# Scatters that read their places from the table, from four pairs of row buffers

### What is the reference?

```python
def _L0_ffn_ref(x, gate_w, w1, w2, w3, sw1, sw2, sw3):
    t = x.reshape(-1, DIM)                      # 4096 tokens of 256
    scores = jax.nn.softmax(t @ gate_w.T, axis=-1)
    weights, indices = jax.lax.top_k(scores, TOP_K)   # 2 of 16
    y = jnp.zeros_like(t)
    for e in range(N_EXPERTS):
        w_e = jnp.sum(jnp.where(indices == e, weights, 0.0), axis=-1)
        y = y + _swiglu(t, w1[e], w3[e], w2[e]) * w_e[:, None]
    z = _swiglu(t, sw1, sw3, sw2)               # shared, 352 wide
    return (y + z).reshape(shape)
```

### What does the change do?

The scatters read their places from `places` itself, the copy and the spare operation ahead of them are gone, there are four pairs of row buffers in place of two, and the scatters are spread over 30 chunk steps in place of 33, so that some steps have two. The semaphores of the scatters are shared with those of the results that are sent later, whose counts start from what the scatters leave.

```diff
+PAIRS = 4
 EARLY = 14
...
-    places = chunks * (EARLY - SCATTERS_FROM)
+    places = chunks * (EARLY - SCATTERS_FROM - 1)
...
             place = chunks * (t - SCATTERS_FROM) + c + 1
-            while place > 0 and tile < -(-TILES * place // places):
+            while place > 0 and tile < min(TILES, -(-TILES * place // places)):
                 yield "scatter", tile, 0
                 tile += 1
...
+    SCATTERED = 32 * TILES // PAIRS
...
-        self.scattered = [k.sem(f"moe0_scattered{i}") for i in range(2)]
-        self.kept = [k.sem(f"moe0_kept{i}") for i in range(RESULTS)]
+        self.scattered = self.kept = [k.sem(f"moe0_sent{i}") for i in range(PAIRS)]
...
-        self.place = sb("moe0_place", [P, 4], U32)
-        self.pairs = sb("moe0_pairs", [P, 2, 2, ROW])
+        self.pairs = sb("moe0_pairs", [P, PAIRS, 2, ROW])
...
         if what == "scatter":          # VectorE
-            par = t % 2
-            if begun(t - 1):
-                dve.wait_ge(m.scattered[par], (t - par) * 16)
+            pair, turn = t % PAIRS, t // PAIRS
+            if turn > 0:
+                dve.wait_ge(m.scattered[pair], 32 * turn)
             for j in range(2):
-                normalise(m.pairs[:, par, j, 0:D], t)
-            v.tensor_copy(m.pairs[:, par, :, D].bitcast(U32), cols(k.pair_no, t, 2)).then_inc(m.rows_ready, 1)
+                normalise(m.pairs[:, pair, j, 0:D], t)
+            v.tensor_copy(m.pairs[:, pair, :, D].bitcast(U32), cols(k.pair_no, t, 2)).then_inc(m.rows_ready, 1)
...
-                dve.wait_ge(m.kept[r], (b - r) * 4)
+                dve.wait_ge(m.kept[r], m.SCATTERED + (b - r) * 4)
...
         if what == "scatter":          # GpSimd
-            par = t % 2
+            pair = t % PAIRS
             pool.wait_ge(m.rows_ready, t + 1)
-            chain.link(g.tensor_copy(m.place[:, 2 * par:2 * par + 2], cols(m.places, t, 2)))
-            g.tensor_tensor(k.pool_spare[:, 0:1], k.minus_half[:, 0:1], k.minus_half[:, 0:1], ALU.add)
             for j in range(2):
-                at = bass.IndirectOffsetOnAxis(m.place[:, 2 * par + j:2 * par + j + 1], 0)
-                g.indirect_dma_start(m.sorted_in, at, m.pairs[:, par, j, :], None).then_inc(m.scattered[par], 16)
+                at = bass.IndirectOffsetOnAxis(m.places[:, 2 * t + j:2 * t + j + 1], 0)
+                g.indirect_dma_start(m.sorted_in, at, m.pairs[:, pair, j, :], None).then_inc(m.scattered[pair], 16)
...
-    for par in range(2):               # SyncE, ahead of the fetches
-        sp.wait_ge(m.scattered[par], 16 * TILES)
+    for scattered in m.scattered:
+        sp.wait_ge(scattered, m.SCATTERED)
```

More of the change, by code:

```diff
@@ L536, in wait_finished @@
         for kept in self.kept:
-            eng.wait_ge(kept, 16 * SLOTS // RESULTS)
+            eng.wait_ge(kept, self.SCATTERED + 16 * SLOTS // RESULTS)
         for par, stored in enumerate(self.stored):
```

### What did one profiled run look like?

One profiled execution on the slowest core, in us unless ns is written; L12 is line 12 of the kernel. 1 busy time (PEld: TensorE's weight loads), 2 busy tenths in 40 slices (PEclk: granted clock), 3 DMA queues, 4 the chain that ended last, 5 costly groups with the idle time before them and its releaser, 6 DMA issues.

```text
span 1877.7 us, 32636 instructions
## 1 busy us (share of the span) xinstructions
PE 1791.1 (95%) x10023; PEld 1412.8 (75%) x10024; DVE 1267.9 (68%) x3640; ACT 778.2 (41%) x1579; POOL 467.0 (25%) x742
## 2 busy tenths in 40 slices
PE   8999999989979997769999999999999999999997
PEld 6566666577757775548888888888888888888886
DVE  5787777465423333677797787878878778877843
ACT  2776777632223333433334333433433433443221
POOL 2455555516844444010001001100100110110000
PEclk9999999999999998879999999999999999999999
DMA  9910000002333332510220221122022112202210
GB/s 355 228 28 1 0 0 1 1 12 96 119 96 106 106 108 88 218 59 27 91 86 23 74 90 54 37 90 85 6 90 85 55 41 91 85 6 74 74 46 12
DMA packets 92161, 138.18 MB, mean 74 GB/s; under 512 B 18564, under 2 KB 76164, under 8 KB 91524
## 3 DMA queue, kind: packets, MB, share of 16 engines
q1 hardware_dynamic: 85124, 117.83, 19.6%
q0 software_dynamic: 6912, 18.92, 2.9%
HBM read 98.51 MB, written 38.22 MB: 73 GB/s over the span
## 4 chain that ended last, share of the span: by engine, by line
PE 40%; issue 39%; DVE 9%; POOL 8%; ACT 2%; DMA 1%; DVEq 0%; POOLq 0%; ACTq 0%; SPq 0%
PE bank L620 5%; PE bank L194 5%; PE bank L641 4%; PE bank L1344 4%; POOL sorted_in L868 3%; PE bank L203 2%; PE bank L1302 2%; PE bank L1407 2%; PE bank L1350 2%; PE bank L1332 2%; PE bank L1435 1%; PE bank L631 1%; PE bank L549 1%; PE bank L1414 1%; POOL down_w L2238 1%
## 5 line engine op out<-in xcount | busy, mean ns | idle before, releaser
L194 PE MATMUL bank<-moe_xT,up_w 128*128 128x256 f32 x2304 | 546.0, 380 | 0.0
L194 PEld LDWEIGHTS bank<-moe_xT,up_w 128*128 128x128 f32 x2304 | 438.8, 191 | 59.9
L237 ACT ACTIVATE moe_silu<-bank 128x256 f32<-128x256 f32 x288 | 110.6, 384 | 567.0 <-PE bank L194 565.0
L203 PE MATMUL bank<-down_w,moe_hT 128*128 128x256 f32 x1152 | 302.5, 385 | 3.5 <-ACT moe_y L240 2.1
L203 PEld LDWEIGHTS bank<-down_w,moe_hT 128*128 128x128 f32 x1152 | 207.2, 190 | 35.3 <-issue 6.6
L1598 DVE TENSOR_REDUCE tops<-bank 128x4 f32<-128x1024 f32 (+1 forms) x96 | 117.5, 1224 | 56.1 <-PE bank L1344 54.0
L1497 ACT ACTIVATE probs<-bank 128x1024 f32<-128x1024 f32 x96 | 98.7, 1028 | 80.3 <-PE bank L1350 80.3
L336 POOL TENSOR_TENSOR moe_prstd<-moe_pmv,minus_half 128x2 f32<-128x2 f32 x16 | 12.4, 776 | 456.8 <-DVE moe_pmv L314 456.8
L304 DVE TENSOR_TENSOR moe_hT<-moe_silu,bank 128x256 f32<-128x256 f32 x256 | 107.7, 421 | 8.8
L303 DVE TENSOR_TENSOR moe_silu<-moe_silu,up_w 128x256 f32<-128x256 f32 x192 | 81.1, 422 | 44.1 <-ACT moe_silu L237 38.6
L620 PE MATMUL bank<-up_w,moe_xT 128*128 x320 | 109.5, 465 | 0.9 <-ACT moe_xT L686 0.6
(11 more groups left out here) (314 smaller groups left out, 3303.6 us busy)
## 6 DMA issues: line engine op xcount, KB each, us to landing
up_w<-comb_rows SPq DMA_DIRECT2D x32, 768.0 KB, 5.5
m<-decay_rows SPq DMA_DIRECT2D x16, 1024.0 KB, 5.0
comb_got<-results SPq DMA_DIRECT2D x16, 768.0 KB, 7.7
moe_rows<-sorted_in SPq DMA_DIRECT2D x80, 128.5 KB, 2.1
sorted_in<-zero SPq DMA_DIRECT2D x10, 1024.0 KB, 9.7
down_w<-comb_rows SPq DMA_DIRECT2D x16, 512.0 KB, 8.3
up_w<-in_up SPq DMA_DIRECT2D x2, 3168.0 KB, 15.5
up_w<-in_up SPq DMA_DIRECT2D x2, 2304.0 KB, 12.5
```

Source lines behind the costliest of these rows:

```text
L194: last = mm(k.bank[:, UP_BANK + i % 3, half * S:(half + 1) * S], m.w_up[:, c, at + half * m.inter:at + (half + 1) * m.inter], m.xT[:, par, ...
L203: last = mm(k.bank[:, SUM_BANK, j * D:(j + 1) * D], m.hT[:, i % 3, j * P:(j + 1) * P], m.w_down[:, m.expert(i), :], start=(i == 0 and j == ...
L237: nc.scalar.activation(m.silu[:, i % 3, :], k.bank[:, UP_BANK + i % 3, 0:S], ACT.Silu).then_inc(m.silu_ready, 1)
```

### What were the times without the change?

| what | before |
| --- | --- |
| median of three runs | 1885.06 us |
| profiled execution, its time and its span | 1879.46 us, 1877.7 us |
| TensorE busy | 1791.1 us (95%) |
| VectorE busy | 1267.9 us (68%) |
| ScalarE busy | 778.2 us (41%) |
| GpSimd busy | 467.0 us (25%) |
| TensorE busy, 450 to 470 us | 20.00 of 20 us, clock 1.00 |
| TensorE busy, 528 to 540 us | 6.40 of 12 us, clock 0.72 |

### Did it help?

Run time went down by 0.82%.

The changed kernel takes 1869.91 us (median of four runs, 1868.38 to 1871.41) against 1883.92 us before. The ratio is 0.9918 with a 95% interval of 0.9896 to 0.9939, so it is faster by 11 to 20 us. Its profiled execution took 1868.38 us, with a span of 1866.6 us.

The account below looks back on a forecast made before the run. The prediction took GpSimd's scatter sends to set the end of the shared-part stage. It counted 11 us from GpSimd and about 1 us from shorter TensorE idle time ahead of the blocks, forecasting 1873 us, range 1866 to 1881 us.

Parts of the forecast that it names:

- GpSimd's work per tile set the end before: Shared-part stage: GpSimd sets its end; without the copy and the spare operation, 64 sends take about 84 us, 11 us less.
- the predicted sum of 94.9 us: Scatter stage: GpSimd's 64 sends, gaps, copies, spare operations and idle time, nearly the whole stretch from first to last send.
- The four pairs take away most of VectorE's waits for landings: Shared part: most of VectorE's 46.2 us of waits go, with TensorE waits; TensorE ends 6 to 8 us sooner.
- The denser steps supply the last tile in time: End of the scatter stage: the denser scatter steps supply the last tile in time; no separate size given.
- About 1 us from the start of the blocks: Ahead of the blocks: TensorE idles for less time, after which its clock stood lower; about 1 us gained.
- The strongest way to the other side: Scatter stage: queue keeps sends at old pace, two-scatter steps delay products TensorE awaits; about 1888 us, no own chance given.
- the count of what the change touches: Whole kernel: 11 us from GpSimd, about 1 us ahead of the blocks; all later stages only move forward.

### Why the time fell, and where the prediction was right and wrong

The kernel became 14.0 us faster (1883.92 to 1869.91 us). In the profiled executions 11.2 us lie in the stage in which GpSimd scatters while TensorE works on the shared part: from the table of places to TensorE's first turn of a block's rows it went from 102.6 to 91.4 us. The main cause is that GpSimd no longer copies places and runs a spare operation ahead of each tile's two sends; with those two put back into the changed kernel, the stage took 101.6 us. The copy and the spare operation were only taken away together, so which of them weighs more is not shown. The four pairs of buffers are needed for the full gain: with the places read directly and the scatters over 33 chunk steps, the stage took 95.3 us with two pairs and 90.6 us with four. About 2.9 us more come from the last microseconds of the program, by a side effect of the shared semaphores: GpSimd's closing drain, its last instruction but for semaphores, fell from 7.5 to 3.6 us. Each of these lengths is of one execution; that of the kernel before, run twice with the stage the same, was 102.6 and 104.0 us.

- **GpSimd's work per tile set the end before, and taking away the copy and the spare operation is worth about 11 us.** The cause is right, for both parts of the change together; that the 11 us came out is partly luck. From its first copy to the end of its last send GpSimd took 97.1 us before (430.88 to 527.95 us); the predicted sum of 94.9 us left out 2.2 us of idle time ahead of the copies, nearly all of it waits for VectorE. The 64 sends now run from 434.34 to 517.15 us, 82.8 us, where the prediction had 84. So GpSimd's part became 14.3 us shorter, and the stage only 11.2 us, since TensorE now ends last. With the copy and the spare operation taken away alone, on two pairs, the stage shrank by 7.3 us to 95.3 us and the kernel took 1878.26 us: VectorE could fill a pair only after its landing, and TensorE's last product waited for VectorE. Four pairs alone shortened the stage by 1.5 us, no more than executions of one stage differ, since GpSimd keeps its old pace. The two limits stood close behind each other, and the gains do not add up: 7.3 and 1.5 alone, 11.2 to 12.0 together.
- **The four pairs take away most of VectorE's waits for landings, and so TensorE ends the shared part 6 to 8 us sooner, about when the last rows land.** The end came, and a little more of it, but not by this way. TensorE ended the shared part 526.55 - 429.78 = 96.8 us after the places were ready, and now 520.04 - 432.50 = 87.5 us, 9.2 us sooner; VectorE's waits fell from 46.2 to 15.6 us. With four pairs alone, however, VectorE still waited 31.4 us and TensorE ended at 93.2 us, while with two pairs and without the copy and the spare operation VectorE waited 12.2 us and TensorE ended at 91.6 us. With four pairs and the copy and the spare operation back in the changed kernel, VectorE waited 34.7 us and TensorE ended at 97.9 us, no sooner than in the kernel before. So GpSimd's pace took away more of these waits than the number of buffers did. This step of the prediction failed: it gave the waits to the wrong part of the change. TensorE has become the last: the first fetch follows the store of its last product, not the last rows. With the scatters over 33 steps, the chain that ended last holds no scatter from the table of places to that product, so faster scatters would gain nothing more there.
- **The denser steps supply the last tile in time.** They do, but the old density does as well: with the scatters over 33 chunk steps in place of 30 the kernel took 1869.29 us, with a stage of 90.6 us, and VectorE did not wait for landings at all. This part of the change has no measurable effect on the time.
- **About 1 us from the start of the blocks.** Not shown. From the first turn of rows to the first row of the next layer it took 745.3 - 532.35 = 213.0 us before and 736.0 - 523.86 = 212.1 us after. But the kernel before with four semaphores took 754.5 - 538.97 = 215.5 us and the changed kernel with six 740.9 - 527.84 = 213.1 us, so 0.9 us is within what executions differ by.
- **The strongest way to the other side, a queue that holds the sends at the old pace,** did not come. Sends that follow each other start 1.26 us apart, 0.96 us of send and 0.30 us of gap, and the transfers land a median 2.7 us after issue, as before. Nor did the steps with two scatters hold TensorE up: from 450 to 510 us it was busy for 60.00 of 60 us. The Trainium skill, in "Perfetto Trace Analysis", section "DMA Instruction — SWDGE (GPSIMD)", states that the profile's end of such a send is when its descriptors are written, not when the data has moved; the trace agrees, with 0.96 us against 2.7 us.
- **The other step that failed is the count of what the change touches.** The prediction summed GpSimd and the start of the blocks to 12 us and said that all later stages only move forward. It passed over the shared semaphores, and so put the end of the program at nothing. There GpSimd's closing drain gave 2.9 us: it took 7.5 us with six semaphores for its transfers and 3.6 us with four. The kernel before with four semaphores had 3.6 us, the changed kernel with six had 7.8 us. The measured time is 3.1 us below the forecast of 1873 us; 1.1 us of that are the kernel before itself, whose median went from 1885.06 us (three runs) to 1883.92 us (four).

### What carries over to other kernels?

When two limits stand close behind each other, here GpSimd's 2.9 us a tile and the return of a buffer, taking one away gives only what the other leaves; test each part alone and both together, and look at which chain ends last afterwards. Long waits for buffers need not mean that there are too few: here a faster sender took away 34.0 us of them, and twice the buffers 14.8 us. Operations of 0.2 us ahead of each pair of sends count when the sending engine is the one that sets the end. Look at the last lines of the span too: a change of semaphores can move the end of the program without touching any work.

### What did the hardware show that was not expected?

GpSimd's closing drain took 7.5 to 7.8 us in three kernels whose indirect transfers used six semaphores and 3.6 us in five whose transfers used four, whatever the pairs. Only four and six were tried, the kernels with six also had two semaphores more in the whole program and two that the scatters kept to themselves, and what GpSimd does in that time is not shown. It counts only as far as it outlasts the landing of the last store, 2.9 us here. The Trainium skill, in "VectorE: DVE Perf Modes", section "The DRAIN you can't avoid", says that the drains which the runtime puts at a program's start and end are about 12 ns on all five engines. The drains here stand at a line of the program itself, so whether they are the same is not shown: SyncE's took 7 ns and VectorE's 17 ns, but ScalarE's 616 ns, TensorE's 1247 ns and GpSimd's the 3.6 to 7.8 us measured here, and the measured numbers decide.

A send is also a little shorter without the operations ahead of its pair: the median is 960 to 963 ns in the four kernels without them and 987 to 990 ns in the four with them. Over the 64 sends the busy time fell by 1.2 us, from 64.8 to 63.6 us.
